# First step of a Strassen-Winograd kernel by eight plain quarter products

**Profile.** How to read it: one execution, slowest core, us unless ns; L and a number is a source line. 1 busy time by engine, 2 the same in 40 slices (tenths; PEclk the granted TensorE clock), 3 DMA queues, 4 the chain that set the end, 5 groups by cost and what they waited for, 6 DMA issues and landing times. The chain is left out here.

```text
span 2455.1 us, 32770 instructions
## 1 busy us (share of the span) xinstructions
PE 2342.8 (95%) x10816; PEld 1062.9 (43%) x10816; DVE 2037.1 (83%) x2660; ACT 1999.8 (81%) x3458; POOL 1885.4 (77%) x1414
## 2 busy tenths in 40 slices
PE   4399999999999999999999999999999999999997
PEld 2144444444444444444444444444444444444443
DVE  4689898988979889898988989889897877777764
ACT  5888878888788888879879788988878888877963
POOL 2887878778787878878878787778877777778763
PEclk9699999999999999999999999999999999999999
DMA  4377677777877777677797677776699666667745
GB/s 155 89 194 202 166 193 204 189 201 185 269 203 200 201 203 185 162 212 202 210 277 197 171 196 189 212 201 179 167 266 249 171 181 171 147 171 198 180 108 133
DMA packets 244202, 465.64 MB, mean 190 GB/s; under 512 B 16448, under 2 KB 37952, under 8 KB 244032
## 3 DMA queue, kind: packets, MB, share of 16 engines
q1 hardware_dynamic: 174400, 329.32, 38.4%
q0 software_dynamic: 69632, 134.23, 32.8%
HBM read 307.25 MB, written 156.24 MB: 189 GB/s over the span
## 5 line engine op out<-in xcount | busy, mean ns | idle before, releaser
L470 PE MATMUL banks<-n_hi,w_hi 128*128 128x512 f16 x3584 | 1362.4, 380 | 64.0 <-POOL n_lo L889 61.2
L470 PE MATMUL banks<-n_lo,w_hi 128*128 128x512 f16 x3584 | 1362.2, 380 | 0.0
L470 PE MATMUL banks<-n_hi,w_lo 128*128 128x512 f16 x3584 | 1361.6, 380 | 0.0
L560 ACT ACTIVATE n<-xs,coef 128x128 f32<-128x128 f32 x2048 | 856.7, 506 | 74.6 <-DVE coef L741 74.6
L542 ACT ACTIVATE banks<-banks,bias,z_scale 128x512 f32<-128x512 f32 x512 | 362.4, 745 | 263.6 <-DVE banks L666 259.4
L470 PEld LDWEIGHTS banks<-n_hi,w_hi 128*128 128x128 f16 x3584 | 351.3, 98 | 493.7 <-issue 45.4
L470 PEld LDWEIGHTS banks<-n_hi,w_lo 128*128 128x128 f16 x3584 | 351.5, 98 | 425.5 <-issue 4.4
L470 PEld LDWEIGHTS banks<-n_lo,w_hi 128*128 128x128 f16 x3584 | 351.4, 98 | 421.6 <-issue 3.2
L712 DVE SCALAR_TENSOR_TENSOR gated<-banks,threshold,gated 128x1024 f32<-128x1024 f32 x256 | 328.4, 1283 | 112.9 <-ACT banks L550 110.0
L883 POOL DMA_DIRECT2D gated<-out_t x192 | 235.6, 1227 | 208.8 <-DVE gated L712 204.9
L723 DVE BATCH_NORM_STATS2 stats<-xs 128x6 f32<-128x256 f32 x1024 | 353.8, 414 | 19.0 <-DMA xs<-x_t 12.3
(11 more groups left out here) (72 smaller groups left out, 1918.6 us busy)
## 6 DMA issues: line engine op xcount, KB each, us to landing
out_t<-gated SPq DMA_DIRECT2D x256, 512.0 KB, 5.9
xs<-out_t SPq DMA_DIRECT2D x192, 512.0 KB, 6.0
gated<-out_t POOLq DMA_DIRECT2D x192, 512.0 KB, 7.1
xs<-x_t SPq DMA_DIRECT2D x64, 512.0 KB, 6.0
gated<-x_t POOLq DMA_DIRECT2D x64, 512.0 KB, 7.4
landed<-w_t SPq DMA_DIRECT2D x26, 512.0 KB, 4.6
w_split<-split_hi SPq DMA_DIRECT2D x84, 128.0 KB, 5.0
w_split<-split_lo SPq DMA_DIRECT2D x84, 128.0 KB, 2.0
```

The lines of the kernel that those rows point to most:

```text
L470: last = nc.tensor.matmul(banks[:, bank(step, phase, e // 2).start + e % 2, :], w[:, phase, e, k * P:(k + 1) * P], n[:, quarter, k, :], st ...
L560: last = nc.scalar.activation(of_sample(to, s), of_sample(src, s), ACT.Identity, scale=coef[:, b % 2, 0, col:col + 1], bias=coef[:, b % 2, ...
```

**Starting point.**

- median of three runs: 2457.64 us
- profiled execution, its own time: 2456.69 us
- its span: 2455.1 us
- PE busy: 2342.8 us (95%)
- DVE, ACT, POOL busy: 2037.1 (83%), 1999.8 (81%), 1885.4 us (77%)
- ACT normalisation (L560), 8 to a pair: 506 ns each
- ACT gate (L542), 2 to a post: 745 ns each
- ACT magnitude (L550), 1 to a post: 1023 ns each

**Task.**

```python
# x: (64, 16, 8, 1024); W: (1024, 1024); four layers, each:
def layer(x, W, b, threshold):
    n = _gn(x)                       # group norm: 32 groups of 32 channels, per sample
    gate = sigmoid(einsum('bcnd,ed->bcne', n, W) + b)
    gated = n * gate
    return x + where(abs(gated) < threshold, 0.0, gated)
```

**Modification.** The first step no longer uses sums: eight products of the quarters as they are, two accumulated in PSUM to each quarter of the output. VectorE normalises every second pair of the first step's input. The combinations of weights, and the second to fifth parts of the split weights, move behind it into the slots of the first step. Loads, statistics and splits of the start are reordered, and layer 0's weights land in `t_a`, `t_b`, `u_sum` and `v_sum`. The second step has slots of its own for statistics, coefficients and normalisation, and layer 1's first weights are prepared some slots later.

```diff
+FIRST_PHASES = [(A11_B11, B11), (A12_B21, B21), (S1_T1, B11), (A22_T4, B21),
+                (S1_T1, B12), (A22_T4, B22), (A11_B11, B12), (A12_B21, B22)]
+FIRST_POST_SLOT = {1: C11, 2: C11 + 1, 5: C21, 6: C21 + 1, 9: C22, 10: C22 + 1, 13: C12, 14: C12 + 1}
+FIRST_RING = {B11: 0, B21: 1, B12: 2, B22: 0}
+FIRST_LOW_ON_DVE = {(B11, 0): 1, (B11, 1): 2, (B21, 0): 3}
+FIRST_LOW_ON_POOL = {(B21, 1): 1, (B12, 0): 2, (B12, 1): 3, (B22, 0): 4, (B22, 1): 5}
...
+SECOND_NORM_SLOT = [(3, 4), (4, 5), (5, 6), (6, 7), (7, 8), (8, 9), (10, 11), (12, 13)]
...
+FIRST_HIGH_WEIGHT_SLOT = {(0, 2): 4, (0, 3): 5, (1, 2): 6, (1, 3): 6, (0, 4): 8, (1, 4): 8, (2, 2): 9, (2, 4): 10,
+                          (3, 4): 10, (3, 2): 11, (2, 3): 13, (3, 3): 13}
...
+FIRST_COMBINE_SLOT = {(0, 0): 0, (0, 1): 0, (0, 2): 2, (0, 3): 2, (1, 0): 3, (1, 1): 3, (1, 2): 4, (1, 3): 4,
+                      (2, 0): 5, (2, 1): 5, (2, 2): 6, (2, 3): 6, (3, 0): 6, (3, 1): 7, (3, 2): 7, (3, 3): 8}
...
         @block.tensor
-                    if step == 0 and k == 0:
-                        pe.wait_ge(w_lo_ready, first_split(phase, e))
+                    if step == 1 and k == 0 and phase in (S2_T2, S1_T1, S3_T3, S4_B22):
+                        pe.wait_ge(w_lo_ready, weights_done(0, e, {S2_T2: 2, S4_B22: 2, S3_T3: 3, S1_T1: 4}[phase]))
...
+            def first_tile(i, e):
+
+                phase, quarter = FIRST_PHASES[i]
+                bank_of = (1 - i // 2 % 2) * QUARTER + e
+                for k in range(QUARTER):
+                    if e == 0 and k % 2 == 0:
+                        wait_first_low(pe, quarter, k // 2)
+                    if i < 4 and k == 0:
+                        pe.wait_ge(w_lo_ready, weights_done(0, e, i // 2))
+                    for w, n in ((w_hi, n_hi), (w_hi, n_lo), (w_lo, n_hi)):
+                        last = nc.tensor.matmul(
+                            banks[:, bank_of, :], w[:, phase, e, k * P:(k + 1) * P], n[:, FIRST_RING[quarter], k, :],
+                            start=(i % 2 == 0 and k == 0 and w is w_hi and n is n_hi),
+                            stop=(i % 2 == 1 and k == QUARTER - 1 and w is w_lo))
+                last.then_inc(products, 1)
...
+            spread_sums(0, 0)
+            spread_sums(0, 1)
+            for i in range(len(FIRST_PHASES)):
+                for e in range(QUARTER):
+                    if i == 4 and e % 2 == 0:
+                        pe.wait_ge(kept, nth(0, C11 + e // 2) + 1)
+                    if i == 6 and e % 2 == 0:
+                        pe.wait_ge(kept, nth(0, C21 + e // 2) + 1)
+                    if (i, e) == (5, 0):
+                        pe.wait_ge(kept, nth(0, C21) + 1)
+                        spread_sums(1, 0)
+                    if (i, e) == (6, 0):
+                        pe.wait_ge(w_max_ready, prep_index(1, 0) + 1)
+                    first_tile(i, e)
+                    if (i, e) == (0, 0):
+                        spread_sums(0, 2)
+                        spread_sums(0, 3)
-            for step in range(steps):
+            for step in range(1, steps):
...
         @block.scalar
-            for e in range(QUARTER):
+            for e in range(2):
                 sum_piece(0, e, 0)
                 sum_piece(0, e, 1)
-                if e in (1, 2):
-                    normalise_pair(e - 1)
-                    high_part(0, A11_B11, e - 1)
+            high_weights(0, 0, 0)
+            normalise_pair(0)
+            first_high_part(B11, 0)
+            first_high_part(B11, 1)
+            high_weights(0, 1, 0)
+            for e in range(2, QUARTER):
+                sum_piece(0, e, 0)
+                sum_piece(0, e, 1)
+            high_weights(0, 2, 0)
+            high_weights(0, 3, 0)
+            normalise_pair(2)
+            first_high_part(B21, 0)
+            first_high_part(B21, 1)
             for e in range(QUARTER):
-                high_weights(0, e, 0)
-            for b in range(2):
-                normalise_pair(2 + b)
-                high_part(0, A12_B21, b)
-            for e in range(QUARTER):
-                for part in range(1, 4):
-                    high_weights(0, e, part)
-                normalise_pair(QUARTER + e)
+                high_weights(0, e, 1)
+            normalise_pair(4)
+            first_high_part(B12, 0)
+            first_high_part(B12, 1)
+            normalise_pair(6)
...
         @block.vector
+            def normalise_pair(j):
+
+                quarter, pair = FIRST_PAIR_ORDER[j]
+                dve.wait_ge(spread, j // 2 + 1)
+                for c in range(2):
+                    to, src = normed(quarter, 0, pair)[:, c, :], xs[:, j % X_RING, c, :]
+                    for s in range(SAMPLES):
+                        col = (j % 2 * 2 + c) * SAMPLES + s
+                        last = nc.vector.tensor_scalar(
+                            of_sample(to, s), of_sample(src, s), coef[:, j // 2 % 2, 0, col:col + 1],
+                            coef[:, j // 2 % 2, 1, col:col + 1], ALU.mult, ALU.add)
+                    last.then_inc(normed_dve, 1)
...
-            for j in range(4):
-                statistics(0, j)
-                if j % 2 == 1:
-                    aggregate(j // 2)
+            statistics(0, 0)
+            statistics(0, 1)
+            aggregate(0)
             scale_weights(0, 0)
             spread_coef(0)
+            normalise_pair(1)
+            low_weights(0, 0, 0)
             scale_weights(0, 1)
-            low_part(0, A11_B11, 0)
+            first_low_part(B11, 0)
+            first_low_part(B11, 1)
+            statistics(0, 2)
+            statistics(0, 3)
+            aggregate(1)
+            low_weights(0, 1, 0)
             scale_weights(0, 2)
+            spread_coef(1)
             scale_weights(0, 3)
...
+            normalise_pair(3)
+            low_weights(0, 2, 0)
+            low_weights(0, 3, 0)
...
         @block.gpsimd
-            low_part(0, A11_B11, 1)
-            low_part(0, A12_B21, 1)
-            for e in range(QUARTER):
-                if e < 2:
-                    coefficients(2 + e)
-                for order in range(4):
-                    combine(0, e, order)
+            first_low_part(B21, 1)
+            coefficients(2)
+            coefficients(3)
             for slot in range(-SLOTS, SLOTS * steps + 2):
...
+                for sums in first_in_slot(slot, FIRST_COMBINE_SLOT):
+                    combine(0, *sums)
```

More of the change, by code:

```diff
@@ L213, in wait_free, with nth, twice, wait_normed @@
                 post = {B11: C11, B22: C22, B12: C12, B21: C21}[quarter] + pair
-                engine.wait_ge(gated_ready, POSTS * (step - back) + post + 1)
+                engine.wait_ge(gated_ready, nth(step - back, post) + 1)
                 last = {B11: A11_B11, B21: A12_B21, B22: S4_B22}
-                if quarter in last:
+                if step == back:
+                    wait_first_low(engine, quarter, pair)
+                elif quarter in last:
                     wait_low(engine, step - back, last[quarter], pair)
-        def norm_count(step, quarter, pair):
-            return 16 * step + 2 * pair_order(step).index((quarter, pair)) + 2
+        def nth(step, post):
+            return POSTS * step + (post if step > 0 else FIRST_PLACE[post // 2 * 2] + post % 2)
+        def twice(step, a):
+            return 2 * (step - 1) + a + 1
+        def wait_normed(engine, step, quarter, pair):
+            j = pair_order(step).index((quarter, pair))
+            if step > 0:
+                engine.wait_ge(normed_act, 8 + 16 * (step - 1) + 2 * j + 2)
+            elif j % 2 == 0:
+                engine.wait_ge(normed_act, j + 2)
+            else:
+                engine.wait_ge(normed_dve, j + 1)
         def bank(step, phase, pair):
@@ L228, in z_of @@
         def z_of(step, post):
+            if step == 0:
+                first = (1 if post // 2 * 2 in (C11, C22) else 0) * QUARTER + 2 * post_pair(post)
+                return banks[:, first:first + 2, :]
             return banks[:, bank(step, POST_PHASE[post // 2 * 2], post_pair(post)), :]
@@ L243, in products_of, with first_split_pair, in_slot, first_in_slot @@
         def products_of(step, phase, tile):
-            return STEP_TILES * step + QUARTER * phase + tile + 1
+            return (FIRST_TILES + STEP_TILES * (step - 1) if step > 0 else 0) + QUARTER * phase + tile + 1
         def split_pair(step, phase, pair):
-            return SLOTS * step + 2 * phase + pair + 1
-        def in_slot(slot, table, first):
-            return [(step, entry) for step in range(max(slot // SLOTS, first), min(slot // SLOTS + 2, steps))
+            return 8 + SLOTS * (step - 1) + 2 * phase + pair + 1
+        def first_split_pair(quarter, pair):
+            return FIRST_PAIR_ORDER.index((quarter, pair)) + 1
+        def in_slot(slot, table):
+            return [(step, entry) for step in range(max(slot // SLOTS, 1), min(slot // SLOTS + 2, steps))
```

(110 more changed lines are left out.)

174 lines of the change are left out of this document (109 added, 65 removed).

**Forecast.** TensorE was taken to bound the kernel almost everywhere, so time could come only from its idle start. First step 51 us shorter (106 against some 157 us), 16 us taken back: net 35 us of 2457.6, 2422 us, range 2406 to 2439.

**Outcome.** The kernel now needs 1.4% less time.

The changed kernel takes 2422.62 us (median of four runs, 2419.88 to 2423.33) against 2456.66 us before (four runs): ratio 0.9864, 95% interval 0.9849 to 0.9879. That is 34.0 us less, and 0.6 us above the forecast. The profiled execution of the changed kernel took 2419.88 us, with a span of 2418.3 us.

The account below looks back on a forecast made before the run.

Parts of the forecast that it names:

- Where TensorE starts: Start of the first step: the first tile may start near 20 us, where the first product began at 39.60 us before.
- The products: First step: 83 us of products and 3 us at the half clock, giving 106 us without waits.
- What was taken back: First step and its end: 16 us off the gain, from 10 us of waits and a second step about 6 us late.
- the 106 us reckoned without waits: End of the first step: start near 20 us, 83 us of products, 3 us at the half clock; 51 us less.
- The later steps: Steps after the first: claimed to stay as they are, apart from the second starting about 6 us late.

**Why the prediction was right, and which of its terms were off.**

**Main cause.** The first step ends 34.2 us sooner, at 123.7 instead of 157.9 us from the start, for two reasons: TensorE no longer stands for 37.8 us between the second and third product while sums of weights and activations are made for it (at the price of 10.4 us of extra products), and the work of the start is ordered so that the first step's operands are made earlier. Each part was measured alone. With only the order of loads, statistics and splits at the start changed, and the seven products kept, the first step ended 12.7 us sooner (kernel 2442.18 us, ratio 0.9928 to the kernel before on its chip). With only the plain products, the late weight sums and VectorE's share of the normalising, and the old order, it ended 21.2 us sooner (2435.05 us, ratio 0.9926). These add up to 33.9 us. By the timed ratios the two parts can't be told apart in size; the end of the first step shows the products as the larger. VectorE's half of the normalising is a part of the second: with it undone in the changed kernel the first step ended 4.9 to 5.7 us later; the kernel took 2427.47 us, which the timing alone does not part from the changed kernel. The plain products and the late sums were not measured apart.

**The number.** The changed kernel took 2422.62 us where 2422 were forecast. That this is within 0.6 us is in part luck: on a second chip it took 2425.38 against 2454.58 us before, 29.2 us less instead of 34.0, and terms of the forecast missed in both directions, as the next points show.

**Where TensorE starts.** The prediction put the first product near 20 us; it came at 19.22 us. But the early first product is not what counts: held until 32.76 us in the changed kernel, the second step started only 1.1 to 1.9 us later, since TensorE's later wait for ScalarE shrank from 10.96 to 4.14 us. With the whole order of the start put back, the second step started 12.2 to 13.0 us later. So what counts, as long as that wait stands, is that the work of ScalarE, VectorE and GpSimd for the first step starts early.

**The products.** 83 us were reckoned for 384 matmuls, and 3 us for the half clock (a matmul every 0.427 us instead of every 0.216). 384 times 0.2157 us are 82.8 us, and 17 matmuls at the half clock cost 3.6 us. This term was right.

**What was taken back.** The prediction took back 16 us: 10 us of waits for the later weight pieces and the second quarter, and 6 us by which the second step would start late because ScalarE had about 67 us of work in 62. The sum held: the second step began 17.7 us after the 106 us reckoned without waits. But both terms missed, and that their sum came out is luck. The waits of the first phase were 4.0 us (0.35, 0.24 and 3.40). The second step did not wait at its start: its first matmul came 0.2 us behind the last one of the first step. In their place stood one wait of 10.96 us in the middle (the remaining 2.7 us are mostly the small products described next and a little more half clock). The prediction did not see this wait, although the diff shows its place: TensorE runs through its list in order, and ahead of the sixth product it has the two small products that spread the sums of layer 1's first weights. Those sums ScalarE makes only in its slots 6 and 7 (a slot is a place in the helpers' order of work):

```profile
84.25 1.05 ACT L702 ACTIVATE split_hi<-landed 128x1024 f16<-128x1024 f32 x1
...
86.24 3.23 ACT L654 ACTIVATE n<-xs,coef 128x128 f32<-128x128 f32 x8
89.37 1.04 ACT L702 ACTIVATE split_lo<-landed 128x1024 f16<-128x1024 f32 x1
90.32 0.19 ACT L702 ACTIVATION_READ_ACCUMULATOR split_lo<-landed 128x1 f32 x1
```

These are ScalarE's records in the changed kernel; the last ends at 90.5 us, and TensorE, idle since about 79.7 us, goes on at 90.65 us. So the engine named was right, ScalarE, and the place and the reason were wrong. ScalarE did have about the 67 us of work, but not in 62 us: from the second product to the second step it was busy for 67.2 of 85.6 us and itself waited for the rest. Late was the place of the two sums in its order. With the two sums made two slots earlier that wait was gone and the first step ended 8.8 us sooner, at 114.9 us; but the second step then took 83.0 us instead of 76.4 us (79.3 us in another execution of the changed kernel), so that 3.7 to 6.6 us came back, and the kernel took 2420.43 us. What came back was a wait of 2.45 us for a low part that stood on GpSimd behind a weight sum, and 21 matmuls at the half clock (none and 14 in the two executions of the changed kernel). Here an order that hid one wait moved a part of it to the next; that the helpers had too much work for the time, as foretold, no run shows.

**The later steps.** The prediction left them as they are. The second step is the exception: it took 76.4 and 79.3 us in two executions of the changed kernel, against 74.5 us before. Behind it "as they are" holds: most pairs of steps of the first three layers take 147.2 to 147.6 us in both kernels. The profiles differ by 4.5 us there. The kernel before shows twice eight matmuls at the half clock behind waits of 2.20 and 2.17 us (3.4 us), the changed one none behind its waits of 1.93 and 1.25 us at these places; the shorter waits are most of the rest. The clock's share is not the change's doing: the same changed kernel, run again, had 16 such matmuls behind its second step, and 14 within it.

**What to carry to other kernels.**

Where a fast scheme with fewer products needs sums before it can begin, run the first step on the plain operands and make the sums beside it: here 10.4 us of extra products did away with a wait of 37.8 us, and a new wait of 11 us took its place. Then look at what the bound engine has in its queue for later work: two tiny matmuls for the next layer, put where their input came late, held it for 11 us. And judge such a change by the point at which the stage ends, not by the time of one run, when chance of the clock is as large as the terms in question.

**What the runs showed of the hardware.**

The half clock (a granted clock of 0.50, the level of 1.2 GHz, at which a matmul follows the last by 0.427 us instead of 0.216) comes and goes between executions of one kernel. Behind the same wait of 3.13 to 3.15 us inside the sixth product of the second step, the changed kernel had no matmul at the half clock in one execution and 14 in another. The clock granted behind the wait was 1.00 in the one (180.6 to 187.0 us) and 0.50 in the other (181.4 to 187.4 us). The first matmul behind the wait, in the execution with half clock:

```profile
181.47 0.61 PE L531 MATMUL banks<-n_hi,w_hi 128*128 128x512 f16 x1 [3.15 <-POOL n_lo L1033]
```

It took 0.61 us, where the one at 180.64 us in the changed kernel's first profile took 0.39 us.

In these traces VectorE and GpSimd hold each other up by whole operations. VectorE's and GpSimd's timelines in the changed kernel:

```profile
40.95 2.15 DVE L868 TENSOR_SCALAR n<-xs,coef 128x128 f32<-128x128 f32 x8
...
44.37 4.64 POOL L1081 TENSOR_TENSOR t_a<-t_a 128x512 f32<-128x512 f32 x1 [1.74 <-DVE w_lo L918]
...
48.07 5.74 DVE L868 TENSOR_SCALAR n<-xs,coef 128x128 f32<-128x128 f32 x8
49.09 1.27 POOL L1085 TENSOR_TENSOR t_a<-t_a 128x512 f32<-128x512 f32 x1
50.32 2.13 POOL L1039 TENSOR_TENSOR n_lo<-n,n_hi 128x1024 f16<-128x1024 f32 x1
```

Eight normalisations take VectorE 2.15 us beside an almost idle GpSimd and 5.74 us while GpSimd runs a sum and a low part; GpSimd's own sum took 4.64 us a little before, beside four weight splits of VectorE that kept their 1.27 us each; the next such sum took 1.27 us, while VectorE's normalisations stood. The 5.74 us are close to 2.15 us of normalising and the 1.27 and 2.13 us of GpSimd's two operations. The last normalised pair took 5.74 or 5.75 us in every kernel here in which VectorE normalises. The Trainium skill ("Trainium Architecture — The Big Picture", "What this means for kernel authors") says that these two engines share a pair of ports to SBUF under an exclusive lock; the trace agrees, since in each of the two cases one engine kept its pace and the other stood. The slow normalising comes ahead of the first gating in VectorE's order, and ScalarE waits 4.49 us for that gating, ahead of the sums that TensorE needs.
